# Conditioned attention block on one core: the values of batch 4 and the second norm's sums in other places of TensorE's order

## What was changed

The values of batch 4 move from step 6 to step 5, ahead of the first output projection, and write to the second x bank in place of the values' own bank. ScalarE's inversion of their sums and VectorE's multiplication by it move to step 5 as well. The second output projection, which writes to that same bank, now waits for that multiplication. Of the two sum matmuls of the second norm, which both stood behind the second scores of batch 6, one is put ahead of them, where the values of batch 4 stood, and the other stays behind them.

```diff
--- before.py
+++ after.py
@@ -176,7 +176,7 @@
             return (r_banks[:, n, :] if n < 3 else v_bank[:, :]).rearrange("p (b t) -> p b t", t=S)
 
         def ctx_bank(b):
-            return {B - 2: y_bank, B - 1: x_bank[1]}.get(b, v_bank)
+            return {B - 4: x_bank[1], B - 2: y_bank, B - 1: x_bank[1]}.get(b, v_bank)
 
         def gate_chunk(i):
             return 1 + 3 * (i // 2)
@@ -327,12 +327,12 @@
                                    start=k == 0, stop=k == KT - 1)
                 mm.then_inc(done, 1)
 
-            def sum_squares():
+            def sum_squares(k):
                 pe.wait_ge(x2_ready, 1)
-                for k in range(KT):
-                    pe.wait_ge(sq2_ready, k + 1)
-                    mm = pe.matmul(x_bank[0][:, :], ones[:, :], square2[:, k, :], start=k == 0, stop=k == KT - 1)
-                mm.then_inc(ss2_done, 1)
+                pe.wait_ge(sq2_ready, k + 1)
+                mm = pe.matmul(x_bank[0][:, :], ones[:, :], square2[:, k, :], start=k == 0, stop=k == KT - 1)
+                if k == KT - 1:
+                    mm.then_inc(ss2_done, 1)
 
             def sum_squares_cut():
                 pe.wait_ge(onesr_ready, 1)
@@ -412,13 +412,14 @@
                 if 1 <= s and s + 2 < B:
                     turn_qk(s + 2)
                 if s == B - 3:
+                    pe.wait_ge(turned_ready, 2 * B)
+                    pe.wait_ge(v_ready, B)
+                    values(s - 1)
                     pe.wait_ge(ld_w[0], 16)
                     pe.wait_ge(ctx_ready, HB)
-                    pe.wait_ge(turned_ready, 2 * B)
-                    pe.wait_ge(v_ready, B)
                     out_project(x_bank[0], 0, 0, wo_done)
                 if s == B - 2:
-                    values(s - 2)
+                    sum_squares(0)
                 scores_t(s)
                 if s == 0:
                     turn_qk(2)
@@ -427,9 +428,10 @@
                 if 1 <= s < B - 3:
                     values(s - 1)
                 if s == B - 3:
+                    pe.wait_ge(ctx_ready, HB + 1)
                     out_project(x_bank[1], 0, 1, wo_done)
                 if s == B - 2:
-                    sum_squares()
+                    sum_squares(1)
                 if s + 1 < B:
                     turn_top(s + 1)
             values(B - 3)
@@ -560,9 +562,10 @@
                     take_top(0)
                 if 1 <= s and s + 2 < B:
                     take_qk(s + 2)
+                if s == B - 3:
+                    invert_sums(s - 1)
                 if s == B - 2:
                     square_x2(0, 1)
-                    invert_sums(s - 2)
                 if s == B - 1:
                     root2(0)
                 exps(s)
@@ -766,9 +769,8 @@
                 if s + 3 < B:
                     rotate(s + 3)
                 if s == B - 3:
+                    norm_ctx(s - 1)
                     residual1(0, 0)
-                if s == B - 2:
-                    norm_ctx(s - 2)
             scale_h2(0)
             rest_h2(0)
             norm_ctx(B - 3)
```

## What the kernel has to compute

```python
def ada_rms(x, t, w, tw):
    n = x * jax.lax.rsqrt(jnp.mean(jnp.square(x), axis=-1, keepdims=True) + EPS)
    return n * (w * (1.0 + t @ tw.T))[:, None, :]
...
h = ada_rms(x, time_emb, ln1_w, ln1_tw)
# q, k, v = h @ Wq.T, h @ Wk.T, h @ Wv.T, split into heads; q and k rotated by position
scores = jnp.einsum('bkgsd,bktd->bkgst', qg, k) / jnp.sqrt(jnp.float32(HD))
attn = jax.nn.softmax(scores, axis=-1)
ctx = jnp.einsum('bkgst,bktd->bkgsd', attn, v)
...
x = res + ctx @ Wo.T
res = x
h = ada_rms(x, time_emb, ln2_w, ln2_tw)
mlp = jax.nn.silu(h @ Wg.T) * (h @ Wu.T) @ Wd.T
return res + mlp
```

## The kernel as it stood

| | before |
|---|---|
| median of 3 runs | 129.1 us (129.02 to 129.12) |
| profiled execution | 129.14 us, its span 127.1 us |
| TensorE busy (PE) | 120.0 us, 94% of the span |
| VectorE busy (DVE) | 76.6 us, 60% |
| ScalarE busy (ACT) | 56.8 us, 45% |
| GpSimd busy (POOL) | 32.7 us, 26% |
| granted TensorE clock | 1.00 |

### One profiled run, no edit

The page is one execution under the profiler, slowest core; times in us unless marked ns, Lnnn a source line. Parts: engine busy times, 40 slices in busy tenths (PEclk is TensorE's granted clock), DMA queues, the critical chain, the costliest instruction groups (busy, mean ns, idle before and its releaser), DMA issues.

```text
span 127.1 us, 2148 instructions
## 1 busy us (share of the span) xinstructions
PE 120.0 (94%) x808; PEld 88.5 (70%) x808; DVE 76.6 (60%) x148; ACT 56.8 (45%) x104; POOL 32.7 (26%) x46
## 2 busy tenths in 40 slices
PE   6979999999989989899999999999999999999990
PEld 6856776667655445585687887877878888878760
DVE  2978995678665333749983955575455552255342
ACT  4488343855782856996083457710121011101100
POOL 1125541055225190019999700000000000000000
PEclk9999999999999999999999999999999999999999
DMA  2899980000000000000000000000210000000004
GB/s 68 229 313 391 391 313 3 0 5 0 0 5 3 0 0 5 0 0 0 0 0 5 0 0 0 0 0 0 110 55 5 0 0 0 0 0 0 3 0 165
DMA packets 5209, 6.57 MB, mean 52 GB/s; under 512 B 720, under 2 KB 3152, under 8 KB 5200
## 3 DMA queue, kind: packets, MB, share of 16 engines
q1 hardware_dynamic: 5056, 6.44, 14.7%
q10 hardware_dynamic: 144, 0.00, 0.1%
HBM read 5.40 MB, written 1.05 MB: 51 GB/s over the span
## 4 chain that ended last, share of the span: by engine, by line
PE 80%; DVE 5%; DMA 4%; ACT 4%; SPq 2%; issue 1%; POOL 1%; DVEq 0%; ACTq 0%; POOLq 0%
PE r_banks L216 12%; PE r_banks L218 12%; PE r_banks L217 12%; PE x_bank L216 6%; PE x_bank L218 6%; PE x_bank L217 6%; PE x_bank L253 4%; PE r_banks L297 4%; DMA x<-in_x_t 4%; PE r_banks L281 3%; PE v_bank L320 3%; DVE top L672 3%; PE x_bank L326 3%; ACT prob L490 2%; PE y_bank L264 2%; PE x_bank L334 2%
## 5 line engine op out<-in xcount | busy, mean ns | idle before, releaser
L216 PE MATMUL r_banks<-h_h,w_h 128*128 128x512 f32 x64 | 25.9, 405 | 0.3 <-DVE h_l L699 0.3
L531 ACT ACTIVATE gate<-r_banks 128x512 f32<-128x512 f32 x16 | 9.4, 597 | 37.1 <-PE r_banks L218 37.1
L218 PE MATMUL r_banks<-h_h,w_l 128*128 128x512 f32 x64 | 25.3, 395 | 0.0
L217 PE MATMUL r_banks<-h_l,w_h 128*128 128x512 f32 x64 | 25.2, 393 | 0.0
L708 DVE TENSOR_TENSOR act<-r_banks,gate 128x512 f32<-128x512 f32 x16 | 11.0, 690 | 21.9 <-PE r_banks L218 16.7
L810 POOL TENSOR_TENSOR w_l<-w_s,w_h 128x512 fp32r<-128x512 f32 x12 | 16.6, 1399 | 24.2 <-ACT w_h L459 24.2
L216 PEld LDWEIGHTS r_banks<-h_h,w_h 128*128 128x128 f32 x64 | 12.0, 188 | 3.7 <-issue 1.0
L712 DVE TENSOR_TENSOR act_l<-act,act_h 128x512 fp32r<-128x512 f32 x16 | 14.0, 873 | 0.5
L218 PEld LDWEIGHTS r_banks<-h_h,w_l 128*128 128x128 f32 x64 | 12.0, 188 | 3.1
L217 PEld LDWEIGHTS r_banks<-h_l,w_h 128*128 128x128 f32 x64 | 12.0, 188 | 3.0 <-issue 0.2
L672 DVE TENSOR_REDUCE top<-r_banks 128x8 f32<-128x1024 f32 x8 | 9.8, 1222 | 5.2 <-PE r_banks L281 4.9
(11 more groups left out here) (108 smaller groups left out, 169.5 us busy)
## 6 DMA issues: line engine op xcount, KB each, us to landing
w_s<-in_weights SPq DMA_DIRECT2D x13, 256.0 KB, 6.4
x<-in_x_t SPq DMA_DIRECT2D x3, 256.0 KB, 5.5
out_t<-x SPq DMA_DIRECT2D x3, 256.0 KB, 2.1
tw_s<-in_tw SPq DMA_DIRECT2D x2, 256.0 KB, 4.1
wqkv_s<-in_wqkv SPq DMA_DIRECT2D x1, 320.0 KB, 5.0
x<-in_x_t SPq DMA_DIRECT2D x2, 128.0 KB, 2.8
out_t<-x SPq DMA_DIRECT2D x2, 128.0 KB, 1.9
ident<-in_consts SPq DMA_DIRECT2D x1, 64.0 KB, 5.0
```

Source lines behind the costliest of these rows:

```text
L216: pe.matmul(dst, wh, xh, start=first, stop=False)
L217: pe.matmul(dst, wh, xl, start=False, stop=False)
L218: return pe.matmul(dst, wl, xh, start=False, stop=last)
L531: nc.scalar.activation(gate[:, n % 2, :], r_banks[:, n % 2, :], ACT.Silu).then_inc(g_free, 1)
```

## A guess before measuring

TensorE was taken to bound 38 to 52 us, with GpSimd's late cut keeping it from regaining the delay: 129.1 + 1.04, less up to 0.1 of slack, is 130.1 us, range 129.6 to 130.4; slower 0.81.

## Timing with the edit

New time over old: 1.0077, so slower.

The changed kernel takes 130.01 us (median of 4 runs, 129.94 to 130.21), the kernel before 129.06 us (128.97 to 129.12): a ratio of 1.0077, with a 95% interval of 1.0060 to 1.0094, so it is 0.95 us slower. The engines' sums hardly move: TensorE is busy for 120.7 us in place of 120.0, VectorE for 76.3 in place of 76.6, ScalarE 56.8 in both, GpSimd 32.8 in place of 32.7, and the granted clock is 1.00 in both profiled executions.

What follows compares the result with a forecast made beforehand.

Steps and rivals of the forecast that it cites:

- the chain of waits from 38 to 52 us runs almost wholly through TensorE: From 38 to 52 us TensorE was said to set the time, so a later MLP start ends as a later end.
- TensorE is dense in step 5: Step 5: batch 4's values, ahead of the first output projection, slide all behind them by 1.04 us, batch 6's maxima included.
- The step: Step 5: the forecast's claim that the moved values of batch 4 delay everything behind them on TensorE by 1.04 us.
- taking the values out of step 6 returns nothing: Step 6: the values had run in the shadow of the row maxima (1.24 us), so removing them returns nothing there.
- half of the sums takes their place: Step 6: 0.95 us of the 1.91 us of sums moves into the shadow; TensorE alone would be back at 48.1.
- GpSimd's chain slides whole: Steps 6 to 7: batch 7's cut comes 1.04 us later, TensorE idles some 0.8 us, the MLP starts about 1.0 later.
- up to 0.1 us of slack: Term subtracted in the final sum: up to 0.1 us off the 1.04 us delay.
- the MLP carries the delay to the end: Behind the chain the MLP is matmul after matmul, so its later start ends as an equally later end.
- The way it could have ended without a loss: GpSimd's chain shrinks or overlaps more, the moved half-sum repays 1.04 us, time stays 129.2 us; within 0.2% given 0.13.
- the values' term: Step 5: batch 4's values, placed ahead of the first output projection, cost 1.04 us on TensorE.

## Review

### Why the prediction was right

The forecast was 130.1 us, slower, because GpSimd would keep TensorE from getting back what it lost; 130.01 us was measured against 129.06. The path was right, some of its terms were off, and how near the sum came is in part luck.

The main cause is a pair. The values of batch 4, put ahead of the first output projection, delay all that follows in step 5 by 1.17 us, ScalarE's copy of batch 6's maxima and the weight cut behind it included; and GpSimd, which takes that weight chunk (1.27 us) and two gain multiplications (2.04 us) before it cuts batch 7's maxima, passes the delay on to step 7 in full. TensorE idles 0.71 us for it and the MLP starts 1.17 us later. With the cut put ahead of the two multiplications on GpSimd and nothing else altered, the changed kernel took 129.31 us beside 129.09 for the kernel before (ratio 1.0010, 0.9985 to 1.0035), and its MLP started 0.30 us late rather than 1.17. The same reorder moved the start of the MLP in the kernel before by 0.02 us and shortened the transpose in its chain of waits by 0.07, so the cut came to matter only through the change. With the cut put first in both kernels the moved values still cost 0.39 us by the medians (129.31 against 128.92) and 0.28 by the start of the MLP.

- That the chain of waits from 38 to 52 us runs almost wholly through TensorE: true to 50.05 us in the kernel before. From there to the MLP at 52.55 it ran through ScalarE and VectorE, a stretch that slid with the rest.
- That TensorE is dense in step 5, so that the moved values slide everything: right in kind. The step put it at 1.04 us; in the chains of waits it was 1.19: 1.00 for the values and 0.19 more for the projection behind them, 1.91 us where it had taken 1.72. That 1.72 was a short one: in the two other kernels measured with these values left in step 6 the same projection took 1.82 and 1.83 us, and against those the step comes to 1.08 or 1.09.
- That taking the values out of step 6 returns nothing, since they had run under VectorE's maxima of batch 7: right. With the values moved and the sums not split TensorE idled 1.35 us there, where it had idled 0.35.
- That half of the sums takes their place and TensorE alone would be back within 0.1 us: too good. The half that stays takes 1.05 us, not the 0.95 of a halved sum, so 0.86 comes back of 1.19; with GpSimd out of the way 0.30 us was left.
- That GpSimd's chain slides whole: right. Its weight chunk, gains and cut kept their lengths and began 1.17 us later counted from batch 6's maxima, and TensorE's idle time was put at 0.8 and was 0.71.
- That up to 0.1 us of slack takes something off: not borne out. In the kernel before the cut already held the transpose back by the 0.07 us that the reorder took off it, and the whole 1.17 us passed through.
- That the MLP carries the delay to the end: right, 74.55 us from its first matmul to the end of the span before and after.

The way it could have ended without a loss, that GpSimd's chain shrank or overlapped more, did not come about. The half of the sums that was put too small did not touch the forecast, as TensorE was not what set the time there; the values' term and the slack made it too small for the stage (about 1.0 against 1.17 us). The difference of the medians is 0.95. In the pair of profiled executions the changed kernel reached step 5 0.37 us sooner, by a part of the program that the change leaves alone, and that hid 0.37 of the 1.17; whether the medians lose as much to it is not shown. So the nearness of 130.1 to 130.01 owes something to luck.

The Trainium skill, "GPSIMD Engine Reference", section 4.1 (Engine selection), advises VectorE for elementwise work, as GpSimd is about 2 times slower with two inputs. The trace agrees in direction: a 128x512 f32 multiplication took 1.04 us on GpSimd and 0.69 us on VectorE, 1.5 times, and the subtraction with an fp32r result 1.30 and 0.69 us, 1.9 times. It is such ordinary work, in order ahead of a small cut of 0.5 us, that TensorE waited for here.

### What to carry to other kernels

Before work is moved into an engine's wait, look for the other engines that must arrive before the point where the gain is to be collected. Here two engines, TensorE and GpSimd, reached the transpose together, and a change that delays both by 1.2 us and relieves one by 0.9 still ends 1.2 us late. On an engine that works in order, put the short step that another engine waits for ahead of longer work with later users.

### What the runs showed of the hardware

The same four matmul passes of a 128x512 output projection took different times, each counted from the end of TensorE's work ahead of it: 1.72 us behind the MLP's matmuls, which use the full array, 1.72 to 1.83 us behind transposes, which do too, and 1.91 us behind matmuls that use 32 columns or 32 rows of the array (the values, or the second scores). The chain of waits of the changed kernel from 56 to 65 us, behind MLP matmuls:

```profile
59.18 1.72 PE y_bank L326 x4
```

The chain of waits of the changed kernel with GpSimd's cut put first, from 37 to 53.5 us, behind the values:

```profile
38.57 1.00 PE x_bank L320 x16
39.57 1.91 PE x_bank L326 x4
```

In step 5 the difference lies in when the projection's first weight load starts. From that start to the projection's end it is 1.98 or 1.99 us in all six traces. Behind the transposes the load starts 0.27 us (kernel before) or 0.16 us (the two others that leave the values in step 6) before they end; behind the values it starts 0.07 us before they end. The Trainium skill, "TensorEngine Tiling (Array Packing)", section Key Properties, says that a change of tiling mode drains TensorE. The late load behind the values agrees with that, but the 0.11 us between one start and another behind the same transposes comes without such a change, and no run here took the causes apart.

Executions of code that no edit touched reached step 5 at times from 37.74 to 38.33 us in six traces. In the two latest of them (38.11 and 38.33) an early load of x, which took 5.29 and 5.50 us to land, is on the chain of waits. In the three earliest (37.74, 37.77 and 37.77) it is the load of the positions, 1.97 or 1.98 us, and VectorE's work on them; in the sixth (38.02) it is a load of x of 2.94 us. Why one or the other comes last in an execution is open. Because of this spread the stages were counted from a common instruction here and not from the start of the span.
